# Key and value products of two attention layers, ordered by pairs of blocks

## What was changed

Blocks go by pairs. The values' products of both blocks of a pair are made in one run of 16 instructions and share a bank (256 columns of it for each block), ahead of the next pair's first keys' product; the remainder product comes later, between that pair's second projection and its second keys' product. The values wait longer, so VT has four buffers. VectorE copies a pair's products in two copies of 512 columns where four of 256 stood. ScalarE copies the remainder of a pair after both key-side copies of the next one. VectorE's small setup steps are spread over pairs. No product is left out or added.

```diff
...
     WOM = sb("WOM", [P, 4 * C])
     V3S = sb("V3S", [P, B, 2, C])
     KT = sb("KT", [P, 2, B, KPAD])
-    VT = sb("VT", [P, 3, B, KPAD])
+    VT = sb("VT", [P, 4, B, KPAD])
     st6 = sb("st6", [P, 2, 6])
     mv = sb("mv", [P, 2, 2])
     ve = sb("ve", [P, 2, 1])
...
     HEAD2 = 8
 
 
+    PAIRS = HEAD2
     def keys(n):
         return KT[:, n % 2, :, :].rearrange("p b k -> p (b k)")[:, 0:B * KEYS].rearrange("p (b k) -> p b k", b=B)
 
...
         kv(0)
         for i in range(WARM2):
             pe.matmul(bank[7][:, :], warm[:, 0:P], warm[:, :], start=True, stop=True)
-        for n in range(2 * HEAD2):
+        def g(n):
             l, blk = divmod(n, HEAD2)
             if l == 0 and blk % 4 == 0:
                 pe.wait_ge(in_w0[blk // 4], 32)
...
                 pe.wait_ge(S["g_sb"], n)
             for j in range(2):
                 r = slice(64 * j, 64 * j + 64)
-                mm = pe.matmul(bank[2 + j][:, 0:B * KEYS], w(f"wqT{l}", 128, 128 * blk)[r, :], keys(n)[r, :, :],
-                               start=True, stop=True)
+                mm = pe.matmul(bank[2 + j][:, 0:B * KEYS], w(f"wqT{l}", 128, 128 * blk)[r, :], keys(n)[r, :, :], start=True, stop=True)
             mm.then_inc(S["g_psum"], 1)
-            if n + 1 < 2 * HEAD2:
-                kv(n + 1)
-            pe.wait_ge(S["vt_sb"], n + 1)
-            if n >= 1:
-                pe.wait_ge(S["vom_sb"], n)
+
+        def vo_main(p):
+            l = p // 4
+            pe.wait_ge(S["vt_sb"], 2 * p + 2)
+            pe.wait_ge(S["vom_sb"], 2 * p)
+            for m in range(2):
+                n = 2 * p + m
+                for b in range(B):
+                    for j in range(2):
+                        r = slice(64 * j, 64 * j + 64)
+                        mm = pe.matmul(bank[4 + 2 * j][:, (2 * m + b) * C:(2 * m + b + 1) * C], VT[r, n % 4, b, 0:P],
+                                       w(f"wo{l}", 128, 128 * (n % HEAD2))[r, :], start=True, stop=True)
+            mm.then_inc(S["vo_psum"], 1)
+
+        def vo_rest(p):
+            l = p // 4
+            pe.wait_ge(S["vor_sb"], p)
             for b in range(B):
-                for j in range(2):
-                    r = slice(64 * j, 64 * j + 64)
-                    wo = w(f"wo{l}", 128, 128 * blk)[r, :]
-                    mm = pe.matmul(bank[4 + 2 * j][:, b * C:(b + 1) * C], VT[r, n % 3, b, 0:P], wo, start=True, stop=True)
-            if blk % 2:
-                if n >= 3:
-                    pe.wait_ge(S["vor_sb"], n // 2)
-                for b in range(B):
-                    for h in range(4):
-                        m, r = n - 1 + h // 2, slice(64 * (h % 2), 64 * (h % 2) + 64)
-                        mm = pe.matmul(bank[5 + 2 * (h % 2)][32 * h:32 * h + 32, b * C:(b + 1) * C], VT[r, m % 3, b, P:KPAD],
-                                       w(f"wo{l}", 128, 128 * (m % HEAD2))[r, :], start=True, stop=True)
+                for h in range(4):
+                    n, r = 2 * p + h // 2, slice(64 * (h % 2), 64 * (h % 2) + 64)
+                    mm = pe.matmul(bank[5 + 2 * (h % 2)][32 * h:32 * h + 32, b * C:(b + 1) * C], VT[r, n % 4, b, P:KPAD],
+                                   w(f"wo{l}", 128, 128 * (n % HEAD2))[r, :], start=True, stop=True)
             mm.then_inc(S["vo_psum"], 1)
+
+        for p in range(PAIRS):
+            if p:
+                vo_main(p - 1)
+            g(2 * p)
+            kv(2 * p + 1)
+            if p:
+                vo_rest(p - 1)
+            g(2 * p + 1)
+            if p + 1 < PAIRS:
+                kv(2 * p + 2)
+        vo_main(PAIRS - 1)
+        vo_rest(PAIRS - 1)
 
     def act_pre16(act):
         def kt(n):
...
             act.activation(keys(n), bank[0][:, 0:B * KPAD].rearrange("p (b k) -> p b k", b=B)[:, :, 0:KEYS], ACT.Copy,
                            scale=SCALE[n // HEAD2]).then_inc(S["kt_sb"], 1)
 
-        kt(0)
-        for n in range(2 * HEAD2):
+        def g(n):
             l, blk = divmod(n, HEAD2)
             act.wait_ge(S["g_psum"], n + 1)
             for j in range(2):
                 a = act.activation(G[l][:, :, 2 * blk + j, :], bank[2 + j][:, 0:B * KEYS].rearrange("p (b k) -> p b k", b=B), ACT.Copy)
             a.then_inc(S["g_sb"], 1)
-            if n + 1 < 2 * HEAD2:
-                kt(n + 1)
-            if n == 2:
+
+        def vor(p):
+            act.wait_ge(S["vo_psum"], 2 * p + 2)
+            for h in range(4):
+                r = slice(32 * h, 32 * h + 32)
+                last = act.activation(VOR[p // 4][r, :, p % 4, :], bank[5 + 2 * (h % 2)][r, 0:B * C].rearrange("p (b c) -> p b c", b=B), ACT.Copy)
+            last.then_inc(S["vor_sb"], 1)
+
+        kt(0)
+        for p in range(PAIRS):
+            g(2 * p)
+            kt(2 * p + 1)
+            g(2 * p + 1)
+            if p + 1 < PAIRS:
+                kt(2 * p + 2)
+            if p:
+                vor(p - 1)
+            if p == 1:
                 act.wait_ge(in_rows, 16)
                 act.activation(tg[:, :], row("g"), ACT.Tanh).then_inc(S["tg_ready"], 1)
                 act.activation(sg[:, :], row("gates"), ACT.Exp, scale=-1.0).then_inc(S["sg_e"], 1)
-            if blk % 2:
-                act.wait_ge(S["vo_psum"], n + 1)
-                for h in range(4):
-                    r = slice(32 * h, 32 * h + 32)
-                    last = act.activation(VOR[l][r, :, blk // 2, :], bank[5 + 2 * (h % 2)][r, 0:B * C].rearrange("p (b c) -> p b c", b=B), ACT.Copy)
-                last.then_inc(S["vor_sb"], 1)
+        vor(PAIRS - 1)
 
     def dve_setup(dve, part):
 
...
     def dve_pre16(dve):
         def vt(n):
             dve.wait_ge(S["kv_psum"], n + 1)
-            if n >= 3:
-                dve.wait_ge(S["vo_psum"], n - 1)
-            dve.tensor_copy(VT[:, n % 3, :, :], bank[1][:, 0:B * KPAD].rearrange("p (b k) -> p b k", b=B)).then_inc(S["vt_sb"], 1)
+            if n >= 4:
+                dve.wait_ge(S["vo_psum"], 2 * (n // 2 - 1))
+            dve.tensor_copy(VT[:, n % 4, :, :], bank[1][:, 0:B * KPAD].rearrange("p (b k) -> p b k", b=B)).then_inc(S["vt_sb"], 1)
+
+        def vom(p):
+            dve.wait_ge(S["vo_psum"], 2 * p + 1)
+            for j in range(2):
+                at = 4 * (p % 4) + j
+                dve.tensor_copy(VOM[p // 4][:, :, at:at + 3:2, :].rearrange("p b m c -> p m b c"),
+                                bank[4 + 2 * j][:, :].rearrange("p (m b c) -> p m b c", m=2, b=B)).then_inc(S["vom_sb"], 1)
 
         vt(0)
-        for n in range(2 * HEAD2):
-            l, blk = divmod(n, HEAD2)
-            if n + 1 < 2 * HEAD2:
-                vt(n + 1)
-            dve.wait_ge(S["vo_psum"], n + 1)
-            for j in range(2):
-                last = dve.tensor_copy(VOM[l][:, :, 2 * blk + j, :], bank[4 + 2 * j][:, 0:B * C].rearrange("p (b c) -> p b c", b=B))
-            last.then_inc(S["vom_sb"], 1)
-            if 5 <= n < 10:
-                dve_setup(dve, n - 5)
-            if n in (12, 13):
-                prepare(dve, "dve", [0], n - 16)
+        for p in range(PAIRS):
+            if p:
+                vom(p - 1)
+            vt(2 * p + 1)
+            if p + 1 < PAIRS:
+                vt(2 * p + 2)
+            if 2 <= p < 7:
+                dve_setup(dve, p - 2)
+            if p >= 6:
+                prepare(dve, "dve", [0], p - 10)
+        vom(PAIRS - 1)
```

## What the kernel has to compute

```python
q = (x @ Wq).reshape(B, Nq, h, dh)
k = (context @ Wk).reshape(B, Nk, h, dh)
v = (context @ Wv).reshape(B, Nk, h, dh)
scores = jnp.einsum('bqhd,bkhd->bhqk', q, k) * scale
attn = jax.nn.softmax(scores, axis=-1)
out = jnp.einsum('bhqk,bkhd->bqhd', attn, v).reshape(B, Nq, h * dh)
return out @ Wo + bo
```

## Where the time went without the edit

| | us |
|---|---|
| median of 3 runs | 525.91 |
| lowest, highest | 524.93, 529.28 |
| the profiled execution's own time | 525.86 |
| its span in the profile | 523.9 |
| TensorE (PE) busy | 496.4 (95%) |
| VectorE (DVE) busy | 338.2 (65%) |
| ScalarE (ACT) busy | 271.3 (52%) |

### Profiler output for the unedited kernel

How to read it: one execution, slowest core, us unless ns; L and a number is a source line. 1 busy time by engine, 2 the same in 40 slices (tenths; PEclk the granted TensorE clock), 3 DMA queues, 4 the chain that set the end, 5 groups by cost and what they waited for, 6 DMA issues and landing times.

```text
span 523.9 us, 11227 instructions
## 1 busy us (share of the span) xinstructions
PE 496.4 (95%) x3997; PEld 346.4 (66%) x4002; DVE 338.2 (65%) x960; ACT 271.3 (52%) x955; POOL 107.4 (20%) x236
## 2 busy tenths in 40 slices
PE   7999899999999999999899999997999999999986
PEld 3555588888888888877532444885867645666663
DVE  1365578988988888888464443667964454666632
ACT  2666688778877778868201122307855323334431
POOL 1000111111224222310100001633210011344343
PEclk9999899999999999999999999999999998999999
DMA  8900400000000000000000000000000000000000
GB/s 246 356 4 2 161 1 2 1 2 3 2 0 2 2 1 3 0 1 1 1 0 1 1 1 0 1 1 1 1 1 2 1 1 1 3 3 3 21 3 21
DMA packets 5286, 11.22 MB, mean 21 GB/s; under 512 B 912, under 2 KB 3312, under 8 KB 4848
## 3 DMA queue, kind: packets, MB, share of 16 engines
q1 hardware_dynamic: 4416, 9.88, 5.7%
q10 hardware_dynamic: 816, 0.64, 0.4%
HBM read 9.99 MB, written 0.52 MB: 20 GB/s over the span
## 4 chain that ended last, share of the span: by engine, by line
PE 77%; DVE 9%; ACT 7%; issue 3%; POOL 2%; DMA 1%; SPq 0%; POOLq 0%; ACTq 0%; DVEq 0%
PE psum L542 13%; PE psum L609 11%; PE psum L589 6%; PE psum L1086 5%; PE psum L1501 4%; PE psum L1576 3%; PE psum L1093 3%; PE psum L1428 3%; PE psum L610 3%; PE psum L1415 3%; PE psum L1041 2%; ACT VOR L347 2%; PE psum L1541 2%; PE psum L1277 1%; DMA w_sb<-in_w 1%
## 5 line engine op out<-in xcount | busy, mean ns | idle before, releaser
L567 ACT ACTIVATE E<-psum,nm 128x154 f32<-128x154 f32 x288 | 110.0, 394 | 49.3 <-DVE nm L557 25.0
L542 PE MATMUL psum<-G,xT 128*128 128x308 f32 x256 | 83.7, 434 | 1.0 <-ACT xT L685 0.7
L609 PE MATMUL psum<-VOM,PT 128*128 128x128 f32 x576 | 76.4, 275 | 0.5 <-DVE X L628 0.4
L609 PEld LDWEIGHTS psum<-VOM,PT 128*128 128x128 f32 x576 | 70.0, 192 | 1.0 <-DVE X L628 1.0
L567 ACT ACTIVATION_READ_ACCUMULATOR E<-psum,nm 128x1 f32 x288 | 60.4, 210 | 0.0
L579 DVE TENSOR_TENSOR NM<-E,rr 128x512 f32<-128x512 f32 x72 | 50.0, 694 | 2.5
L596 ACT ACTIVATE PT<-psum 128x640 f32<-128x640 f32 x72 | 50.6, 702 | 1.6 <-PE psum L590 1.6
L542 PEld LDWEIGHTS psum<-G,xT 128*128 128x128 f32 x256 | 42.5, 193 | 12.2 <-issue 6.6
L589 PE MATMUL psum<-cf_sb,NM 128*128 128x128 f32 x288 | 43.8, 274 | 3.8 <-ACT PT L596 2.9
L589 PEld LDWEIGHTS psum<-cf_sb,NM 128*128 128x128 f32 x288 | 33.9, 141 | 19.2 <-issue 9.0
L213 POOL TENSOR_SCALAR ve<-mv 128x1 f32<-128x1 f32 x40 | 7.8, 194 | 157.4 <-DVE mv L209 156.5
(11 more groups left out here) (258 smaller groups left out, 958.4 us busy)
## 6 DMA issues: line engine op xcount, KB each, us to landing
w_sb<-in_w SPq DMA_DIRECT2D x1, 2056.0 KB, 7.6
w_sb<-in_w SPq DMA_DIRECT2D x1, 1610.0 KB, 13.4
w_sb<-in_w SPq DMA_DIRECT2D x7, 192.0 KB, 7.0
w_sb<-in_w SPq DMA_DIRECT2D x4, 256.0 KB, 7.0
w_sb<-in_w SPq DMA_DIRECT2D x1, 1024.0 KB, 10.0
cb_sb<-in_cbf SPq DMA_DIRECT2D x1, 992.0 KB, 15.3
X<-in_x SPq DMA_DIRECT2D x1, 512.0 KB, 12.0
rows_sb<-in_rows ACTq DMA_DIRECT2D x1, 396.0 KB, 4.8
```

Of the source, the lines that this page charges most:

```text
L542: mm = pe.matmul(dst, lhs, G[l % 2][:, t // TPB, h:h + 2, :], start=True, stop=(l != 1))
L567: a = act.activation(E[:, u % 2, j, 0:KEYS], sview(u)[j // 2][:, (j % 2) * KEYS:(j % 2 + 1) * KEYS], ACT.Exp, bias=nm[:, u % 2, j:j + 1], ...
L609: pe.matmul(o, PT[:, u % 2, j, :], VOM[l % 2][:, t // TPB, 4 * g + j, :], start=(g == 0 and j == 0), stop=False)
```

## Forecast, written ahead of the run

The prediction took TensorE's own order to bound the stage. It summed 1.2 us gained over seven pairs and 0.8 us net lost at the end to 0.4 us gained: 525.5 us, between 523.2 and 527.6.

## On the chip

The changed kernel took 522.05 us (median of 22 runs, 521.29 to 525.72); the kernel before took 524.97 us in the same sessions (median of 22, 523.62 to 529.28).

A forecast was written before the change was run, and what follows sets the result against it.

The forecast's parts named there:

- this wait: Between values' product and next keys' product, TensorE waits 0.11 us a pair for ScalarE's key copy; the change removes it.
- the start-up of a run: In each pair, 16 values' products in one run spare one start-up, estimated at 0.05 to 0.2 us.
- the loss at the end: Last keys' product to first attention product: 1.5 us added by a delayed remainder copy; net of the end 0.8 us lost.
- the sign: Whole kernel: faster, by 0.4 us; chances 0.04 faster by over 1%, 0.93 within 1%, 0.03 slower by over 1%.
- the gain per pair: In the stage of paired blocks: 0.17 us gained a pair, times 7, 1.2 us.
- a start-up of the remainder product: Remainder products, now behind a projection, may each pay a start-up not paid before, 0.2 us in the slower case.
- The values' product moved out of the time before the last keys' product: At the stage's end: one values' product of 0.7 us leaves the time before the last keys' product, offsetting the 1.5 us loss.
- The prediction's sum: Whole kernel: 1.2 us gained in the pairs, less 0.8 us net at the end, gives 0.4 us gained.
- The strongest way to slower: Longer end gap prolongs the half-speed stretch by 1.5 us, and remainder start-ups of 0.2 us cancel the gain: 528.3 us.

The follow-up runs named there:

- three small edits: Kernel after with, in the last pair, ScalarE's remainder copy moved before the last key-side copy, the last remainder copy moved into attention, VectorE's bank 6 copied first: 519.15 us.

## Afterwards

### Why the prediction was wrong

The change made the kernel faster because a pair of blocks takes 5.47 us of TensorE's time where it took 6.02, in seven pairs 3.87 us; the stage's end gave 1.54 us of that back. The main cause is a wait: in each pair of the kernel before, one of the two keys' products was held back by about 0.37 us for its key copy. The prediction named this wait, the start-up of a run and the loss at the end, and had the sign. The step that failed is the gain per pair, put at 0.17 us where 0.55 were measured, and in it above all the wait, put at 0.11.

**The wait.** The prediction took the stage to be bound by TensorE's own order, since TensorE showed busy for 5.92 of 6.02 us, and found one wait of 0.11 us a pair, for a key copy behind ScalarE's remainder copy. With ScalarE's order alone changed, the pair took 5.79 us: 0.23 us less. In that run the load of this keys' product still starts 0.05 us after the key copy ends, in every pair, so a part of the wait is left. With every values' product doubled in the old order, eight more cost 0.45 us ahead of the remainder product, where no copy is awaited, and 0.31 ahead of the keys' product; the missing 0.14 us is that part, an estimate from the steps of two runs. The change takes nearly all of it: the remainder copy stands behind the key copies, and ahead of each keys' product something covers its copy, 1.00 us of values' products for the first of a pair and 0.59 us of remainder product for the second.

The misreading: a values' product was taken to last the 0.71 us that its row shows, and only what was left to the next start counted as wait. Matmul ends in the rows are modelled, and a wait can lie under them. The chain of waits of the kernel before showed what TensorE's busy time hid: in each pair it runs from the remainder product through ScalarE alone to the keys' product that waits (start, us, what; L347 is the remainder copy, L335 the copy to G, L327 the key copy, L299 the keys' product):

```profile
33.70 0.37 ACT VOR L347
...
35.26 0.74 ACT G L335 x2
36.01 0.33 ACT KT L327
36.38 0.79 PE psum L299 x4
```

**The start-up of a run.** The prediction estimated 0.05 to 0.2 us for it, and held a start-up of the remainder product against it. Eight products took 0.64 us ahead of the remainder product and 16 took 1.09, so the start-up is 0.19 us: the estimate held, near its upper end. With the 0.02 us that the remainder product costs more in its new place, one start-up spared is 0.17 us a pair; with the 0.37 us of wait that makes 0.54 of the 0.55.

**The remainder product.** The prediction feared 0.2 us for it behind a projection. It takes 0.59 us there and took 0.57 behind the values' products, so the term was 0.02. Its new place does more than cost nothing: with it put back, and ScalarE's order made to fit, TensorE waited 0.52 us a pair for the key copy that the remainder product covers, the pair took 6.23 us, and the kernel 525.96 us.

**The values' product moved out of the time before the last keys' product.** The prediction credited 0.7 us. From the first keys' product to the second both kernels take 2.58 us (9.72 to 12.30 before, 9.89 to 12.47 after): nothing came of it. With no values' product between the first two blocks, TensorE waits there for the key copy, as the kernel after's chain shows (start, us, what):

```profile
11.99 0.44 ACT KT L346
...
12.47 0.79 PE psum L302 x4
```

**The end.** The prediction had 1.5 us lost between the last keys' product and the first attention product, for a remainder copy that now stands behind the last key-side copy. It was right: 5.68 us against 4.14. With that copy put ahead in the last pair alone, the end took 4.34 us.

**The sum.** Seven pairs gave 3.87 us. The first keys' product started 0.17 us later, at 9.89 us for 9.72; it waits for a transfer of weights, and in the traces of all the runs it starts between 9.4 and 11.3 us, so this is scatter. The last keys' product thus started at 50.74 us where it had started at 54.44, 3.70 us sooner; less 1.54 at the end, the first attention product started 2.16 us sooner, at 56.42 instead of 58.58. The prediction's sum was 0.4.

**The clock.** The strongest way to slower was that the longer gap at the end would prolong the stretch at 1.2 GHz behind it. The first profile of the kernel after has no such stretch; a second profile of the same kernel has one. So a longer gap does not decide it. Most of the difference of the profiled spans beyond the stage comes from the clock: 523.9 to 519.9 us is 4.0, of which the stage explains 2.16, and the two profiles of the kernel after, with the same stage, differ by 1.8. At a mean granted clock of 1.00 the spans have a median of 519.7 us for the kernel after (nine of its first 22 runs) and of 522.0 for the kernel before (35 runs, taken later): 2.3 us, nearly what the stage explains. The 2.9 us between the medians has the clock in it as well.

The fourth value buffer is not the cause: with three, a pair took 5.50 us, and the kernel 522.93 us beside 522.55 with four.

### What to carry to other kernels

Where TensorE shows itself busy all the time, add up its products from start to start, and follow the chain of waits: here it ran through ScalarE's copies, and 0.37 us of a pair's 6.02 was a wait that the busy time hid. A weight load that starts just behind a copy's end, here 0.05 us in every pair, may still be released by that copy, though no idle time is shown. Put work that needs no fresh copy where TensorE would wait for one, as the run of 16 and the remainder product here, and make short products in longer runs: a run of them paid 0.19 us once, however long. And look at the end of a pipelined stage by itself: here a copy order that was right inside the stage cost 1.54 us at its end, and three small edits there made the fastest version, 519.15 us.

### What the runs showed of the hardware

In the kernel after, a weight load did not run ahead where the product before it stood on another number of rows: the load path stood idle for 0.42 to 0.44 us between a projection (96 rows) and a values' product (64 rows) and between a keys' product and a projection, and not at all between the values' and the keys' products, both on 64 rows in two halves. The number of rows is not all: between the remainder product, on 64 rows too but with 32 columns of weights, and the keys' product it stood idle for 0.20 us in the kernel before, with the key copy long done. The Trainium skill ("TensorE: Matmul & The Clock Gate", section "The mechanism") says that TensorE pulls a weight load ahead of matmuls in flight when it goes to row groups that do not conflict, or to the background weights. The trace agrees for the products in two halves, where the keys' first load starts at 31.75 us, before the last values' products are through; no run here tells which of the two conditions failed behind a projection.

The granted clock fell to 1.2 GHz behind the stage's end in some executions of a program and stayed at 2.4 GHz in others of the same program, with the same gap before it: the two profiles of the kernel after read 0.50 and 1.00 between 58 and 60 us, and their spans differ by 1.8 us. That is nearly as much as the 2.16 us that the change gained in its stage.
